# Short vectors load through ScalarE's queue, VectorE makes the gate weights' low parts, and the taps of B and C, the output weights' high parts and their low parts change places

## The chip, the core and the metric

One core of a Trainium2 chip runs the whole kernel: TensorE (PE; its weight loads are listed as PEld), VectorE (DVE), ScalarE (ACT), GpSimd (POOL), SyncE (SP, which here only issues transfers) and 16 DMA engines. The metric is the time of one execution in microseconds (us), the median of several runs; lower is better.

## What is computed

A Mamba-2 mixer followed by a mixture of experts, on 2 sequences of 2048 tokens of 512 channels, all in float32:

```
x  = u + mixer(layernorm(u))          # W_in (2184x512), conv of 4 taps, SSD scan, gate, norm, W_out
x  = x + experts(layernorm(x))        # 12 experts, top 2 of a softmax, capacity 427

mixer:  z, xBC, dt = split(u @ W_in.T)              # z 1024, x 1024, B 64, C 64, dt 8
        xBC = silu(conv4(xBC) + b);  dt = softplus(dt + dt_bias)
        Y   = ssd(x * dt, -exp(A_log) * dt, B, C)   # 8 heads of 128, state 64
        g   = (Y + D * x) * silu(z)
        return (g * rsqrt(mean(g*g) + eps) * norm_w) @ W_out.T
```

## The kernel before

The mixer goes over the tokens in 16 blocks of 256 (`BLOCKS`), alternately from the two sequences. Step `n` of its outer loop (n = 0 to 16, written out in full) does three things interleaved: the *front* of block n (projection, conv, activations), the *back* of block n-1 (decays, states, heads, output projection) and the *end* of block n-2 (residual, second layernorm, gate logits). After it come the experts, which the change leaves alone. Every engine has its own hand-written list of instructions, in program order; they meet through semaphores alone. Nothing plans or reorders.

A float32 product runs on TensorE as three float32r products of high and low parts, so every weight is split once: ScalarE casts the high part (`WH`, `OH`), and the low part (`WL`, `OL`) is the staged weight minus the high one. The projection of a block is 17 *pieces* (`piece`, L437) of 12 matmuls (L401) each: piece 0 is B and C together, 1 to 8 are the heads of x, 9 to 16 the gate z. Two PSUM banks take turns, so piece c waits until ScalarE has emptied piece c-2: `evac(c)` (L710: a copy to the ring `RAW`, L718, and a scaled copy, L726) for c up to 8, `gate_silu` (L740, L744) for the others. `RAW` has four places, so `evac(c)` for c from 4 on waits until the conv of piece c-4 is done.

The conv is VectorE's: `conv` (L1034) copies three columns in (L1040) and out (L1042) and then does the three remaining *taps* (L1050), each a multiply-add of two operands in SBUF. `convs(0)` is B and C (tile `BC`, three taps in a row that depend on each other), `convs(1, 2)` and so on are two heads each (tile `XC`, six taps that alternate between the heads). In a step's back part, VectorE also makes `BD` (`b_decay`, L1112: B from PSUM times a decay; read by the state matmuls, L530) and `CBM` (`cb_mask`, L1128, from PSUM; read by GpSimd's `mix`). GpSimd's work in a step is `spans` (L347: `AH`, then `AL`), four `mix` (L357), a copy of the state, and sums of squares. All its operands are in SBUF.

In the kernel's head, SP issues the loads in one list: u, a table, the weights of B, C and dt, four quarters of the weights of x (L279), then eleven short vectors (L280 to L290: conv weights and biases, norm weights, `a_log` and so on; semaphore `d_small`), then four quarters of the weights of z (L292), two tables, four quarters of the output weights (L297) and the next u. ScalarE waits for `d_small` (L906) before step 0, TensorE before `dt_turn` (L432). In step 0 ScalarE makes the high parts of z between its `evac`s (`gates_high`, L785), GpSimd their low parts (L387, semaphore `g_wz`; the first z piece waits for them), ScalarE the high parts of the output weights after its activation-table load in the second half of the step (`out_high`, L790), and VectorE their low parts (`out_low`, L933: four in step 0 after `fixed`, which readies three small constants, four in step 1). A step's last chain is ScalarE's `u_high` (L810) and VectorE's `u_low` (L985), which the next step's first matmuls (L424) need.

## Time and profile before

| | us |
|---|---|
| median of 3 runs (lowest, highest) | 1170.1 (1168.83, 1170.61) |
| the profiled execution | 1173.14 |
| its span, first to last instruction | 1171.0 |
| PE busy in the span | 1024.1 (87%) |
| DVE busy | 887.5 (76%) |
| ACT busy | 656.0 (56%) |
| POOL busy | 360.7 (31%) |

The span is what the rows and windows of the profile divide; 2.1 us of the profiled execution lie around it. Busy time of TensorE is modelled at its ends (a matmul of 256 columns is listed with 0.28 us, and the next one starts 0.12 us after it), so a wait of TensorE is best read from start to start.

### The profile page before, as it was taken

Reading aid. Unit: us, or ns where it says so; the run is one execution under the profiler, and the core shown is the slowest. Engines: PE = TensorE matmul, PEld = TensorE weight load, DVE = VectorE, ACT = ScalarE, POOL = GpSimd, SP = SyncE. Lnnn points to the kernel's source line nnn. Section 1 sums busy time; section 2 is a strip of 40 time slices with the busy share of each in tenths; the row PEclk is TensorE's granted clock in tenths of the full one; section 3 lists DMA queues with packets and bytes.
Section 4 is the critical chain, followed back from the end, with each engine's and each line's share of the span. In section 5 each row is a group of like instructions: output and inputs, shape, how many; then the busy total and the mean of one; then the engine's idle time right before and its main releaser. Section 6 shows DMA issues by size and latency. Waiting matters only on the chain. (4 is left out here: it accounts for less than half of the span.)

```text
span 1171.0 us, 20871 instructions
## 1 busy us (share of the span) xinstructions
PE 1024.1 (87%) x7476; PEld 916.4 (78%) x7476; DVE 887.5 (76%) x2218; ACT 656.0 (56%) x1605; POOL 360.7 (31%) x274
## 2 busy tenths in 40 slices
PE   5689999999999999999999999999999755787830
PEld 5678989899999989899989989898998545565620
DVE  6787979797979796979797878888786758585530
ACT  5747475656565656665665657565746225464520
POOL 1131313131313131322313131314132210688854
PEclk9889999999999999999999999999999775797775
DMA  8010101010111111110102010202010221799874
GB/s 268 12 36 20 55 20 55 19 55 29 46 36 37 37 37 37 37 46 28 55 20 73 2 72 2 73 1 72 1 55 1 91 50 36 206 201 184 170 93 62
DMA packets 47268, 71.24 MB, mean 61 GB/s; under 512 B 12144, under 2 KB 19056, under 8 KB 47152
## 3 DMA queue, kind: packets, MB, share of 16 engines
q1 hardware_dynamic: 37856, 48.42, 12.8%
q0 software_dynamic: 9312, 21.52, 10.0%
q8 instruction: 58, 0.95, 0.3%
q14 instruction: 42, 0.34, 0.1%
HBM read 42.47 MB, written 28.51 MB: 61 GB/s over the span
## 5 line engine op out<-in xcount | busy, mean ns | idle before, releaser
L401 PE MATMUL bank<-uL,WH 128*128 128x256 f32 x1088 | 323.0, 297 | 20.8 <-ACT XC L726 15.8
L401 PE MATMUL bank<-uH,WL 128*128 128x256 f32 x1088 | 309.2, 284 | 0.0
L401 PE MATMUL bank<-uH,WH 128*128 128x256 f32 x1088 | 308.7, 284 | 0.0
L401 PEld LDWEIGHTS bank<-uL,WH 128*128 128x128 f32 x1088 | 207.9, 191 | 38.7 <-ACT XC L726 18.0
L401 PEld LDWEIGHTS bank<-uH,WL 128*128 128x128 f32 x1088 | 208.2, 191 | 1.3
L401 PEld LDWEIGHTS bank<-uH,WH 128*128 128x128 f32 x1088 | 207.8, 191 | 0.0
L1050 DVE SCALAR_TENSOR_TENSOR XC<-RAW,CW,XC 128x256 f32<-128x256 f32 x384 | 186.9, 553 | 0.0
L718 ACT COPY RAW<-bank 128x256 f32<-128x256 f32 x144 | 54.0, 375 | 167.2 <-DVE XC L1050 70.1
L373 POOL TENSOR_TENSOR XC<-XC 128x512 f32<-128x512 f32 x48 | 62.0, 1292 | 219.0 <-ACT XC L780 216.7
L357 POOL TENSOR_TENSOR M<-M,CBM 128x512 f32<-128x512 f32 x64 | 86.0, 1363 | 68.7 <-ACT M L752 68.7
L593 PE MATMUL bank<-OL,GH 128*128 128x512 f32 x256 | 104.2, 407 | 0.0
L593 PE MATMUL bank<-OH,GH 128*128 128x512 f32 x256 | 101.3, 396 | 0.0
L593 PE MATMUL bank<-OH,GL 128*128 128x512 f32 x256 | 101.2, 395 | 0.0
L744 ACT ACTIVATE SZ<-bank 128x256 f32<-128x256 f32 x128 | 47.9, 374 | 88.6 <-PE bank L401 88.2
L347 POOL TENSOR_TENSOR AH<-A1H,TAB 128x1024 fp32r<-128x1024 f32 x15 | 28.8, 1917 | 207.3 <-PE bank L521 207.3
L1451 POOL DMA_INDIRECT out<-YS,TO x48 | 76.5, 1593 | 29.6 <-issue 18.0
L1171 DVE TENSOR_TENSOR GL<-XC,GH 128x512 fp32r<-128x512 f32 x64 | 44.0, 688 | 53.8 <-ACT GH L776 53.8
L726 ACT ACTIVATE XC<-bank,CB_,CW 128x256 f32<-128x256 f32 x128 | 73.9, 577 | 0.0
L1050 DVE SCALAR_TENSOR_TENSOR BC<-RAW,CW,BC 128x256 f32<-128x256 f32 x48 | 72.2, 1504 | 1.1
L364 POOL COPY S<-SN 128x512 f32<-128x512 f32 x16 | 11.1, 695 | 183.7 <-PE bank L568 183.7
L559 PE MATMUL bank<-M,XD 128*128 128x128 f32 x512 | 64.0, 279 | 2.8 <-POOL M L357 1.8
L559 PEld LDWEIGHTS bank<-M,XD 128*128 128x128 f32 x512 | 61.3, 195 | 3.2 <-POOL M L357 2.0
(233 smaller groups left out, 2266.2 us busy)
## 6 DMA issues: line engine op xcount, KB each, us to landing
U<-u SPq DMA_DIRECT2D x16, 512.0 KB, 3.7
X<-u SPq DMA_DIRECT2D x16, 512.0 KB, 3.7
out<-X SPq DMA_DIRECT2D x16, 512.0 KB, 2.8
normed<-XN SPq DMA_DIRECT2D x16, 512.0 KB, 2.8
W<-w SPq DMA_DIRECT2D x12, 256.0 KB, 3.9
W<-w SPq DMA_DIRECT2D x24, 128.0 KB, 4.7
XC<-w_in SPq DMA_DIRECT2D x2, 512.0 KB, 6.3
XD<-w_in SPq DMA_DIRECT2D x2, 512.0 KB, 8.0
```

The source lines that it names most:

```text
L347: pool.tensor_tensor(part, src[:, q * HEADS:(q + 1) * HEADS].bitcast(F32).rearrange("p (h o) -> p h o", o=1).to_broadcast([P, HEADS, P]), ...
L357: pool.tensor_tensor(part, part, CBM[:, s // 2, :].rearrange("p (o l) -> p o l", o=1).to_broadcast([P, 4, P]), ALU.mult).then_inc(g_m, 1)
L373: pool.tensor_tensor(XC[b][:, two(0), :], XC[b][:, two(0), :], XC[b][:, two(g), :], ALU.add).then_inc(g_part, 1)
L401: mm = nc.tensor.matmul(out, w[:, c, wcols], x[:, c, ucols], start=k == 0, stop=k == 3 * DC - 1)
L559: nc.tensor.matmul(HB[s][:, k * BT + q * P:k * BT + (q + 1) * P], XD[:, q, h * P:(h + 1) * P], M[:, q, h, :], start=k == 0 and q == 0, sto ...
L593: mm = nc.tensor.matmul(LB[q][:, :], x[g % 2][:, k, t], w[:, h, :], start=g == 0 and k == 0 and i == 0, stop=g == 3 and k == 1 and i == 2)
L718: nc.scalar.copy(RAW[:, ring(c), 3:3 + BT], src).then_inc(a_raw, 1)
L726: nc.scalar.activation(dst, src, ACT.Identity, bias=CB_[:, c:c + 1], scale=CW[:, c, 3:4]).then_inc(a_piece, 1)
L744: nc.scalar.activation(SZ[:, GATE[k], :], IP[(NX + k + 1) % 2][:, 0:BT], ACT.Silu).then_inc(a_piece, 1)
L1050: op = nc.vector.scalar_tensor_tensor(dst, RAW[:, ring(c), k:k + BT], CW[:, c, k:k + 1], dst, ALU.mult, ALU.add)
L1171: nc.vector.tensor_tensor(GL[g % 2][:, :, :], XC[b][:, two(g), :], GH[g % 2][:, :, :].bitcast(F32), ALU.subtract).then_inc(v_gl, 1)
L1451: pool.indirect_dma_start(out_d, bass.IndirectOffsetOnAxis(ap=TO[r][0:WIDTH[q], q:q + 1], axis=0), YS[r][0:WIDTH[q], q, :], None, compute_ ...
```

## The change

Six things move. The eleven loads of short vectors leave SP's list and stand first in ScalarE's, ahead of its first table load. GpSimd no longer makes the low parts of z: VectorE does (`gates_low`), two of them before step 0 and two between the convs of step 0. ScalarE makes two high parts of z before step 0 and the other two after `evac(0)` and `evac(1)` instead of after `evac(2)` to `evac(5)`. Five of the eight high parts of the output weights move ahead, to behind `evac(4)` to `evac(8)`. In step 0, `fixed` and the four `out_low` go behind `x_steps` (`XD`, L1066). And in every step `convs(0)` goes ahead of `b_decay` and `cb_mask`.

```diff
--- before.py
+++ after.py
@@ -184,8 +184,8 @@
 
         d_const, d_small, d_rest, d_late, d_side, v_side = (sem(x) for x in "d_const d_small d_rest d_late d_side v_side".split())
         d_wx, d_wz = ([sem(f"{x}{c}") for c in range(DC)] for x in ("d_wx", "d_wz"))
-        a_wd, v_wd, a_wx, v_wx, a_wz, g_wz, a_wo, v_wo, a_neg, v_fix = (
-            sem(x) for x in "a_wd v_wd a_wx v_wx a_wz g_wz a_wo v_wo a_neg v_fix".split())
+        a_wd, v_wd, a_wx, v_wx, a_wz, v_wz, a_wo, v_wo, a_neg, v_fix = (
+            sem(x) for x in "a_wd v_wd a_wx v_wx a_wz v_wz a_wo v_wo a_neg v_fix".split())
 
         p_dt, p_dtt, p_piece, p_xt, p_gt, p_gate, p_btr, p_cb = (sem(f"p_{x}") for x in "dt dtt piece xt gt gate btr cb".split())
         p_seg, p_ecs, p_st, p_y, p_ut, p_ss, p_out = (sem(f"p_{x}") for x in "seg ecs st y ut ss out".split())
@@ -277,17 +277,6 @@
             sp.dma_start(stage_rest, w_in[:, 2 * DI:PROJ].rearrange("(c p) n -> p c n", p=P)).then_inc(d_rest, 16)
             for c in range(DC):
                 sp.dma_start(stage_x[c], w_in[c * P:(c + 1) * P, DI:2 * DI]).then_inc(d_wx[c], 16)
-            sp.dma_start(CW[:, 1:NX, :], conv_w[0:DI, :].rearrange("(h p) t -> p h t", p=P)).then_inc(d_small, 16)
-            sp.dma_start(CW[:, 0, :], conv_w[DI:DI + P, :]).then_inc(d_small, 16)
-            with nc.allow_non_contiguous_dma(reason="short vectors, once"):
-                sp.dma_start(CB_[:, 1:NX], conv_b[0:DI].rearrange("(h p) -> p h", p=P)).then_inc(d_small, 16)
-                sp.dma_start(CB_[:, 0:1], conv_b[DI:DI + P].rearrange("(p o) -> p o", o=1)).then_inc(d_small, 16)
-                sp.dma_start(NW[:, :], norm_w.rearrange("(h p) -> p h", p=P)).then_inc(d_small, 16)
-            for t, src in ((AN, a_log), (DSK, d_skip), (DTB, dt_b)):
-                sp.dma_start(t[:, :], src.rearrange("(o h) -> o h", o=1).to_broadcast([P, HEADS])).then_inc(d_small, 16)
-            sp.dma_start(SEL[:, :], table[:, C_SEL:C_SEL + HEADS]).then_inc(d_small, 16)
-            sp.dma_start(REVS[:, :], table[:, C_LIST + L_REV:C_LIST + L_REV + EXPERTS]).then_inc(d_small, 16)
-            sp.dma_start(GW[:, :, :], gate.rearrange("(c p) e -> p c e", p=P)).then_inc(d_small, 16)
             for c in range(DC):
                 sp.dma_start(stage_z[c], w_in[c * P:(c + 1) * P, 0:DI]).then_inc(d_wz[c], 16)
             sp.dma_start(stage_pack, table[:, C_PACK:C_PACK + 4 * P]).then_inc(d_late, 16)
@@ -382,9 +371,6 @@
                 squares(n, b)
 
 
-            for c in range(DC):
-                pool.wait_ge(a_wz, c + 1)
-                pool.tensor_tensor(WL[:, c, 0:DI], stage_z[c], WH[:, c, 0:DI].bitcast(F32), ALU.subtract).then_inc(g_wz, 1)
             pool.wait_ge(d_const, 16)
             for n in range(BLOCKS):
                 both(n, n % 2)
@@ -441,7 +427,7 @@
                 if known(n) and n == 0 and c == 1:
                     pe.wait_ge(v_wx, 1 + DC)
                 if known(n) and n == 0 and c == NX:
-                    pe.wait_ge(g_wz, DC)
+                    pe.wait_ge(v_wz, DC)
                 if c == 1:
                     pe.wait_ge(a_dtr, n + 1)
                 elif not (known(n) and n == 0 and c == 0):
@@ -671,6 +657,18 @@
 
         @block.scalar
         def _(act):
+
+            act.dma_start(CW[:, 1:NX, :], conv_w[0:DI, :].rearrange("(h p) t -> p h t", p=P)).then_inc(d_small, 16)
+            act.dma_start(CW[:, 0, :], conv_w[DI:DI + P, :]).then_inc(d_small, 16)
+            with nc.allow_non_contiguous_dma(reason="short vectors, once"):
+                act.dma_start(CB_[:, 1:NX], conv_b[0:DI].rearrange("(h p) -> p h", p=P)).then_inc(d_small, 16)
+                act.dma_start(CB_[:, 0:1], conv_b[DI:DI + P].rearrange("(p o) -> p o", o=1)).then_inc(d_small, 16)
+                act.dma_start(NW[:, :], norm_w.rearrange("(h p) -> p h", p=P)).then_inc(d_small, 16)
+            for t, src in ((AN, a_log), (DSK, d_skip), (DTB, dt_b)):
+                act.dma_start(t[:, :], src.rearrange("(o h) -> o h", o=1).to_broadcast([P, HEADS])).then_inc(d_small, 16)
+            act.dma_start(SEL[:, :], table[:, C_SEL:C_SEL + HEADS]).then_inc(d_small, 16)
+            act.dma_start(REVS[:, :], table[:, C_LIST + L_REV:C_LIST + L_REV + EXPERTS]).then_inc(d_small, 16)
+            act.dma_start(GW[:, :, :], gate.rearrange("(c p) e -> p c e", p=P)).then_inc(d_small, 16)
             nc.scalar.preload_act_table_set(EXP_LN)
 
             def root(k, n):
@@ -817,8 +815,10 @@
                     if front:
                         for k in which:
                             evac(n, b, k)
-                            if known(n) and n == 0 and 2 <= k < 2 + DC:
-                                gates_high(k - 2)
+                            if known(n) and n == 0 and k < 2:
+                                gates_high(k + 2)
+                            if known(n) and n == 0 and k >= RING:
+                                out_high(k - RING)
 
                 if end:
                     root(1, n - 2)
@@ -868,7 +868,7 @@
                     for k in (2 * g, 2 * g + 1):
                         if front and g:
                             gate_silu(n, b, k)
-                        if known(n) and n == 0:
+                        if known(n) and n == 0 and k >= 5:
                             out_high(k)
                     if front and g == 1:
                         silu(n, b, 7)
@@ -903,6 +903,8 @@
                 nc.scalar.copy(WH[:, c, DI:2 * DI], stage_x[c]).then_inc(a_wx, 1)
                 if c == 0:
                     u_high(0)
+            gates_high(0)
+            gates_high(1)
             act.wait_ge(d_small, SMALL)
 
             nc.scalar.activation(AN[:, :], AN[:, :], ACT.Exp).then_inc(a_neg, 1)
@@ -969,6 +971,10 @@
 
             def stage2(n):
                 return 4 * min(n + 4, BLOCKS) + 4 * n
+
+            def gates_low(c):
+                dve.wait_ge(a_wz, c + 1)
+                nc.vector.tensor_tensor(WL[:, c, 0:DI], stage_z[c], WH[:, c, 0:DI].bitcast(F32), ALU.subtract).then_inc(v_wz, 1)
 
             def norm1_stats(n):
                 dve.wait_ge(d_u, (n + 1) * 16)
@@ -1220,11 +1226,17 @@
                     c_decay(m, c)
                 if end and front:
                     norm2(n - 2)
+
+
+                convs(0)
+                if n == 0:
+                    gates_low(2)
                 if back:
                     b_decay(m, c)
                     cb_mask(m)
-                convs(0)
                 convs(1, 2)
+                if n == 0:
+                    gates_low(3)
                 if back and front:
                     carry(m, c, 0)
                 if end and front:
@@ -1257,17 +1269,17 @@
                     low_part(m, c, 1)
                 if front:
                     soft_b(n, b)
+                if front:
+                    x_steps(n, b, 0)
+                if back:
+                    gated(m, c, 3)
+                    low_part(m, c, 2)
+                if front:
+                    x_steps(n, b, 1)
                 if known(n) and n == 0:
                     fixed()
                     for h in range(HEADS // 2):
                         out_low(h)
-                if front:
-                    x_steps(n, b, 0)
-                if back:
-                    gated(m, c, 3)
-                    low_part(m, c, 2)
-                if front:
-                    x_steps(n, b, 1)
                 if back:
                     low_part(m, c, 3)
                 if not front:
@@ -1298,6 +1310,8 @@
                 nc.vector.tensor_tensor(WL[:, c, DI:2 * DI], stage_x[c], WH[:, c, DI:2 * DI].bitcast(F32), ALU.subtract).then_inc(v_wx, 1)
                 if c == 0:
                     u_low(0)
+            gates_low(0)
+            gates_low(1)
             dve.wait_ge(d_small, SMALL)
             dve.wait_ge(d_const, 16)
             dve.wait_ge(a_neg, 1)
```

VectorE's list in the back part of step 2, and alike in steps 1 and 3 to 15. Before (`RS` is the end of the norm of block n-2, `BC` are the taps of B and C):

```order
L949 SCALAR_TENSOR_TENSOR RS<-MVb,RS 128x2
L1116 TENSOR_TENSOR BD<-bank,ESUF 128x512 x2
L1131 TENSOR_TENSOR CBM<-bank,TAB 128x128 x2
L1040 COPY RAW<-TAIL 128x3
L1042 COPY TAIL<-RAW 128x3
L1050 SCALAR_TENSOR_TENSOR BC<-RAW,CW,BC 128x256 x3
L1040 COPY RAW<-TAIL 128x2x3
L1042 COPY TAIL<-RAW 128x6
L1050 SCALAR_TENSOR_TENSOR XC<-RAW,CW,XC 128x256 x6
```

and now, at the same place of VectorE's list:

```order
L951 SCALAR_TENSOR_TENSOR RS<-MVb,RS 128x2
L1046 COPY RAW<-TAIL 128x3
L1048 COPY TAIL<-RAW 128x3
L1056 SCALAR_TENSOR_TENSOR BC<-RAW,CW,BC 128x256 x3
L1122 TENSOR_TENSOR BD<-bank,ESUF 128x512 x2
L1137 TENSOR_TENSOR CBM<-bank,TAB 128x128 x2
L1046 COPY RAW<-TAIL 128x2x3
L1048 COPY TAIL<-RAW 128x6
L1056 SCALAR_TENSOR_TENSOR XC<-RAW,CW,XC 128x256 x6
```

The five instructions of `convs(0)` pass the four of `b_decay` and `cb_mask`; nothing else moves there.

VectorE's list from the last low parts of x to the second pair of convs of step 0. Before (`WL` from `XD` are low parts of x, `TV` is the work on dt):

```order
L1298 TENSOR_TENSOR WL<-XD,WH 128x1024 x2
L995 TENSOR_TENSOR TV<-bank,DTB 128x16
L998 SCALAR_TENSOR_TENSOR TV<-TV 128x16
L1003 TENSOR_SCALAR TV<-TV 128x16
L1040 COPY RAW<-TAIL 128x3
L1042 COPY TAIL<-RAW 128x3
L1050 SCALAR_TENSOR_TENSOR BC<-RAW,CW,BC 128x256 x3
L1040 COPY RAW<-TAIL 128x2x3
L1042 COPY TAIL<-RAW 128x6
L1050 SCALAR_TENSOR_TENSOR XC<-RAW,CW,XC 128x256 x6
```

and now (`WL` from `SZ`, `XN` and `M` are the low parts of z):

```order
L1310 TENSOR_TENSOR WL<-XD,WH 128x1024 x2
L977 TENSOR_TENSOR WL<-SZ,WH 128x1024 x2
L1001 TENSOR_TENSOR TV<-bank,DTB 128x16
...
L1056 SCALAR_TENSOR_TENSOR BC<-RAW,CW,BC 128x256 x3
L977 TENSOR_TENSOR WL<-XN,WH 128x1024
L1046 COPY RAW<-TAIL 128x2x3
L1048 COPY TAIL<-RAW 128x6
L1056 SCALAR_TENSOR_TENSOR XC<-RAW,CW,XC 128x256 x6
L977 TENSOR_TENSOR WL<-M,WH 128x1024
```

Four instructions have come in: two ahead of the work on dt, one behind the taps of B and C, one behind the taps of the first two heads.

ScalarE's list from its start. Before:

```order
L674 ACT_TABLE_LOAD
L679 ACTIVATE RS<-RS 128x2
L681 ACTIVATE RS<-RS 128x2
L695 ACTIVATE U<-U,RS 128x512 x2
L899 CAST WD<-M 128x4x8
```

and now:

```order
L661 DMA CW<-conv_w 128x8x4
L662 DMA CW<-conv_w 128x4
L664 DMA CB_<-conv_b 128x8x1
L665 DMA CB_<-conv_b 128x1
L666 DMA NW<-norm_w 128x8x1
...
L671 DMA GW<-gate 128x4x12
L672 ACT_TABLE_LOAD
L677 ACTIVATE RS<-RS 128x2
L679 ACTIVATE RS<-RS 128x2
L693 ACTIVATE U<-U,RS 128x512 x2
```

Eleven transfers are now issued ahead of the table load and of the norm of the first block, which TensorE's first matmul needs.

## Rows read from the trace of the kernel before

**Rows 1.** Window of step 2: us; each engine's busy us (instructions); granted TensorE clock; DMA.

```profile
119.57:175.71 56.14, 55.40 (x439) 50.73 (x438) 46.97 (x119) 34.67 (x87) 14.33 (x11) 1.00 0.12 39
```

**Rows 2.** TensorE's waits in steps 2 to 15: us in total, times, longest.

```profile
PE bank L401 <- ACT XC L726: 6.1, 14, 0.7
PE bank L401 <- ACT SZ L744: 4.1, 11, 0.4
```

**Rows 3.** Timeline of TensorE in step 2: start, us, instruction, idle before.

```profile
131.09 0.55 PE L530 MATMUL bank<-XD,BD 128*64 128x128 f32 x6
...
136.96 0.39 PE L521 MATMUL bank<-AL,lowR 128*128 128x512 f32 x1
137.73 0.39 PE L401 MATMUL bank<-uL,WH 128*128 128x256 f32 x1 [0.38 <-ACT XC L726]
...
149.77 0.39 PE L401 MATMUL bank<-uL,WH 128*128 128x256 f32 x1 [0.36 <-ACT SZ L744]
```

**Rows 4.** Timeline of VectorE in step 2.

```profile
128.28 1.29 DVE L1116 TENSOR_TENSOR BD<-bank,ESUF 128x512 f32<-128x512 f32 x2
...
130.07 1.75 DVE L1042 COPY TAIL<-RAW 128x3 f32<-128x3 f32 x1
131.73 5.02 DVE L1050 SCALAR_TENSOR_TENSOR BC<-RAW,CW,BC 128x256 f32<-128x256 f32 x3
136.68 0.16 DVE L1040 COPY RAW<-TAIL 128x6 f32<-128x6 f32 x1
...
136.95 2.46 DVE L1050 SCALAR_TENSOR_TENSOR XC<-RAW,CW,XC 128x256 f32<-128x256 f32 x6
```

**Rows 5.** Timeline of GpSimd in step 2.

```profile
129.89 1.91 POOL L347 TENSOR_TENSOR AH<-A1H,TAB 128x1024 fp32r<-128x1024 f32 x1 [11.93 <-PE bank L521]
...
133.61 2.86 POOL L357 TENSOR_TENSOR M<-M,CBM 128x512 f32<-128x512 f32 x2
```

**Rows 6.** Timeline of ScalarE in step 2, evac(5).

```profile
139.10 0.37 ACT L718 COPY RAW<-bank 128x256 f32<-128x256 f32 x1 [1.42 <-DVE XC L1050]
```

**Rows 7.** VectorE's line 1066 in the whole span: ns min/median/max.

```profile
L1066 DVE TENSOR_TENSOR XD<-bank,DT x64: 678/686/693, 51.8 to 898.9; 128x512 f32<-128x512 f32 x64
```

**Rows 8.** Timeline of VectorE in the head and step 0.

```profile
13.64 1.21 DVE L1298 TENSOR_TENSOR WL<-XC,WH 128x1024 fp32r<-128x1024 f32 x1
...
20.11 1.52 DVE L1050 SCALAR_TENSOR_TENSOR BC<-RAW,CW,BC 128x256 f32<-128x256 f32 x3
...
23.03 8.89 DVE L1050 SCALAR_TENSOR_TENSOR XC<-RAW,CW,XC 128x256 f32<-128x256 f32 x6
31.85 2.35 DVE L1040 COPY RAW<-TAIL 128x6 f32<-128x6 f32 x1
...
48.53 1.46 DVE L933 SCALAR_TENSOR_TENSOR OL<-X,NW,OH 128x512 fp32r<-128x512 f32 x2
...
54.27 1.29 DVE L1066 TENSOR_TENSOR XD<-bank,DT 128x512 f32<-128x512 f32 x2 [1.19 <-PE bank L463]
```

**Rows 9.** Timeline of ScalarE in the head and step 0.

```profile
6.72 0.20 ACT L679 ACTIVATE RS<-RS 128x2 f32<-128x2 f32 x1 [4.69 <-DVE RS L962]
...
16.98 0.21 ACT L908 ACTIVATE AN<-AN 128x8 f32<-128x8 f32 x1 [1.75 <-DMA GW<-gate]
...
40.45 1.28 ACT L732 ACT_TABLE_LOAD   x1
...
45.51 1.33 ACT L790 ACTIVATE OH<-XC,NW 128x512 fp32r<-128x512 f32 x2
```

**Rows 10.** Timeline of SP's queue: start, us that the issue took, transfer.

```profile
4.22 0.44 SPq L280 DMA_DIRECT2D CW<-conv_w  x1
...
9.11 2.79 SPq L284 DMA_DIRECT2D CB_<-conv_b  x1
11.94 0.43 SPq L285 DMA_DIRECT2D NW<-norm_w  x1
...
15.42 0.98 SPq L292 DMA_DIRECT2D SZ<-w_in  x2
```

**Rows 11.** DMA view: KB, us from issue to landing; the last output weights.

```profile
BD<-w_out SPq DMA_DIRECT2D x1, 512.0 KB, 10.8
```

More of the change, by code:

```diff
@@ L1259, in step @@
                     soft_b(n, b)
-                if known(n) and n == 0:
-                    fixed()
-                    for h in range(HEADS // 2):
-                        out_low(h)
                 if front:
@@ L1270, in step @@
                     x_steps(n, b, 1)
+                if known(n) and n == 0:
+                    fixed()
+                    for h in range(HEADS // 2):
+                        out_low(h)
                 if back:
```

## The prediction, made before the changed kernel was run

> **What bounds the kernel now.** I read the windows by step first, then TensorE's waits, then the timelines of the engines around each wait. In the repeated steps TensorE is the bound: of the 56.14 us of step 2 it is busy for 55.40, VectorE for 46.97, at a granted clock of 1.00 [rows 1]. What it does not use are two waits in a step. The first is ahead of piece 6, which waits for `evac(4)`: from 136.96 to 137.73 two starts lie 0.77 apart, where a matmul of 512 columns is followed after about 0.23, so 0.54 is lost. The second is ahead of piece 11, for `gate_silu(0)`; the profile lists 0.36 of idle time, and with the modelled end of the matmul before it (0.28 listed, 0.12 to the next start) 0.52 is lost [rows 3]. In steps 2 to 15 the first comes 14 times, the second 11 times [rows 2]: 14 x 0.54 + 11 x 0.52 = 13.3 us.
>
> Both are late because of VectorE. The three taps of B and C take 5.02 us in step 2 and 1.52 in step 0 [rows 4, 8]. Beside them GpSimd runs `AH`, `AL` and two `mix` without a pause, from 129.89 to 136.47 [rows 5]. A tap has both operands in SBUF; one copy takes 1.75 [rows 4]. The pattern is that VectorE gets one such instruction through at the end of each one of GpSimd's: the second copy behind `AH`, then a tap behind `AL` and behind each `mix`. The instruction `XD`, which reads PSUM, takes between 678 and 693 ns in all 64 cases, whatever GpSimd does [rows 7].
>
> The kernel's head and step 0 are bound otherwise: TensorE waits there for a chain of VectorE's convs and ScalarE's `evac`s, and GpSimd's low parts of z do to the taps of the first heads what `AH` does later: six take 8.89 instead of 2.46 [rows 8, 4].
>
> **The change part by part.**
>
> *The taps of B and C go first (steps 2 to 15).* VectorE is free for them at 128.28 [rows 4], the data has been there for long. Two copies take 0.27 (136.68 to 136.95 [rows 4]), three dependent taps alone 1.52 [rows 8], the third of which, 0.48 long, starts 1.04 behind the first: at 129.59, that is 0.30 before GpSimd's `AH` at 129.89 [rows 5]. So all three pass, and `AH` waits until about 130.07. `BD` (1.29 for two [rows 4]) and `CBM` follow while `AH` runs. Their rows lie ahead of GpSimd's in this trace, so what GpSimd does to them isn't shown; the nearest row is `XD`, which reads PSUM too and is never held [rows 7]: I take no delay (the other end, a hold behind `AH`, is a rival's price below). Then the same four places behind GpSimd's four instructions go to two copies and two taps of heads 0 and 1. Behind the last `mix` four taps are left, where before two copies and six taps were: 0.27 + 2 x 0.40 (the pitch of six in 2.46 [rows 4]) = 1.07 less, minus some 0.13 because GpSimd itself starts later, so 0.94 earlier. `evac(5)`, which starts when the conv of piece 1 is done (139.10 [rows 6]), comes 0.94 earlier and with it `mix` 2 and 3, the next convs, `evac(7)` and `gate_silu(0)`.
>
> For TensorE: the first wait goes entirely, as the conv of B and C is done microseconds before it is asked for. What is late next is `BD`: both its halves end at about 131.3, and TensorE's state matmuls, which read them, started at 131.09 [rows 3], so they start at about 131.38, 0.29 late (between 0.2 and 0.4, by the hand-over between engines). At the second wait TensorE is then 0.54 - 0.29 = 0.25 earlier than before, `gate_silu(0)` 0.94, against a wait of 0.52: that goes too. In all: 13.3 - 14 x 0.29 = 9.2 us gained, at the ends 13.3 (`BD` in time) and 0 (rival D). Step 1 has the same collision with GpSimd starting later; I put 0.4 there, an estimate by the same count.
>
> *Low parts of z on VectorE, output weights moved (step 0).* GpSimd no longer holds VectorE: 8.89 - 2.46 = 6.4 for the taps and 2.35 - 0.16 = 2.2 for a copy [rows 8, 4], 8.6 in all. VectorE does four low parts instead, 1.21 each, as the same shape takes there [rows 8]. Two fall ahead of step 0, largely in the 1.75 in which ScalarE waits for the short vectors [rows 9], and the third partly in VectorE's pause before the next convs; together they let the convs of heads 0 and 1 start about 1.1 later. The fourth stands in the way with 1.2. So the chain is 8.6 - 2.3 = 6.3 ahead behind the second pair of convs. Two high parts (0.62 each, two in 1.33 [rows 9]) now stand between it and ScalarE's table load at 40.45 [rows 9], which comes 5.0 earlier; behind it five high parts are gone, 3.1: ScalarE's side of the step's end comes 8.1 earlier. VectorE's side is a little later: the four low parts of the output weights (0.73 each [rows 8]) and the three constants, about 3.5 together, now stand behind the second `XD` (54.27 [rows 8]), which I estimate 6.7 earlier, since the z pieces ahead of it on TensorE follow less quickly than the table load. That costs 0.4. Gain: 7.7. Where SP is free of the short vectors, 11.2 us earlier (4.22 to 15.42 [rows 10]), z and the output weights land early enough for all this.
>
> *Short vectors through ScalarE.* Eleven issues and the table load (1.28 [rows 9]) must be done before the norm of the first block, which ScalarE took up at 6.72 [rows 9], and on which TensorE's first matmul hangs. The lower end: 11 x 0.43 as the quick ones took [rows 10], begun within the first microsecond, plus 1.28: about 6.8, no delay to speak of (0.1). The upper end: the 11.2 that SP spent on them: 13.2, about 6.5 late. Some of SP's issues were long (one 2.79), all while large loads stood ahead in the same queue; one of the same shape as another, at 11.94, took 0.43 when these were through [rows 10]. On ScalarE's queue nothing large stands ahead, but short vectors alone can fill it. I take 2.0, nearer the quick rows.
>
> A rule weighs against this edit. Rows first: on SP's queue the vectors ran behind the weights of x and landed at 16.98, when ScalarE resumed [rows 9]. The Trainium skill (DMA: Bandwidth & Descriptors, "Issuing engines are not separate DMA queues") says that transfers issued by different engines run on the same 16 DMA engines, so that issuing from several "will only save the time on the sequencer"; by it the head would gain SP's time alone, and the vectors would take turns with the large loads. No row here has a transfer issued by ScalarE. What that would give is rival B.
>
> **The sum.** 9.2 + 0.4 + 7.7 - 2.0 = 15.3 us. The profiled execution of before took 1173.1, so it would take 1157.8. It lies 3.0 above the median of 1170.1; from the median I forecast **1154.8 us**. The experts behind are only moved ahead.
>
> **The rivals.** About 0.2% (2.3 us) is what a measurement of this kernel can tell from no change.
>
> *B: the short vectors hold the start.* If DMA engines serve ScalarE's queue and SP's in turn, thousands of small pieces are done only when the large loads are. The latest bound: the eight loads of z and output weights took from 15.42 to 20.25 + 10.8 = 31.05 [rows 10, 11], 15.6; begun behind the weights of x, which were through when the queue gave way at 11.9, they end at 27.5. ScalarE will want the vectors at about 18, so they are up to 9.5 late in place of my 2.0. For it: many small pieces. Against: they are few bytes. Then 1154.8 + 7.5 = 1162.3.
>
> *C, slower: GpSimd gets in before the third tap of B and C.* The margin is 0.30 us; from there on it decides. The tap then waits for `AH` (1.91 [rows 5]), `BD` behind it ends at about 133.3, and the state matmuls start 2.3 later in each of 14 steps: 32.2 - 13.3 = 18.9 lost, 6.1 gained in the rest, 1170.1 + 12.8 = 1183. The same price holds if `BD` is held by `AH`. For it: the margin is small. Against: start times in the steps repeat to some hundredths, and `XD` is not held.
>
> *D: VectorE wins nothing in the middle steps.* If GpSimd's four instructions let none of the copies and taps of heads 0 and 1 through, `evac(5)` comes as before and the second wait takes all back. Then only the head counts: 1170.1 - 6.1 = 1164. Against: in step 2 one got through behind each [rows 4, 5].
>
> **How the numbers follow.** My case 0.60, B 0.20, D 0.08, C 0.10, no effect at all 0.02. My case alone spans 1149 (no wait for `BD`, no delay of the start) to 1159 (a start 6.5 late). To reach 8 in 10 the range goes on to 1165, which takes in most of B and D; it leaves out C. Faster by over 0.2%: 0.86, within 0.2%: 0.03, slower: 0.11.
>
> **What would show it.** Right: in steps 2 to 15 the taps of B and C take 1.5 and end ahead of `AH`; TensorE has a wait of some 0.3 ahead of the state matmuls and none ahead of pieces 6 and 11; the step lasts about 55.4. In step 0 six taps take 2.5 and the table load stands some 3 us earlier than 40.45. ScalarE's first activation comes at about 8.7. Wrong: taps of B and C that last until `AH` is over, or a first activation after 13, or ScalarE idle for the short vectors past 20.

## The result, and the profile after

The changed kernel takes 1156.9 us (median of 4 runs, 1155.48 to 1158.48) where the kernel before took 1170.3 beside it: a ratio of 0.989, 95% interval 0.987 to 0.991, so 13.3 us less. The profiled executions are 17.7 apart (spans of 1171.0 and 1153.3); the one of before (1173.14) took longer than its four timed runs and the one of after (1155.48) is the lowest of its four, so the windows below, with the experts behind them, add up to 17.7.

First the windows of the kernel before, then of the changed one, cut at the start of step 0, of step 1, of step 2, of step 15 and of the experts (a window's left end is where the step starts) (us; busy us and instructions of TensorE, its weight loads, VectorE, ScalarE, GpSimd; granted clock; DMA share and GB/s):

```profile
13.87:61.39 47.52, 34.31 (x240) 32.39 (x241) 35.82 (x77) 33.90 (x80) 9.97 (x4) 0.92 0.36 120
61.39:119.57 58.18, 55.79 (x413) 50.38 (x413) 47.17 (x110) 31.67 (x80) 14.59 (x11) 0.95 0.05 19
119.57:851.60 732.03, 722.53 (x5671) 662.16 (x5671) 609.23 (x1542) 451.58 (x1131) 187.06 (x143) 1.00 0.11 38
851.60:971.30 119.70, 92.30 (x650) 81.26 (x650) 85.91 (x227) 47.45 (x115) 29.38 (x22) 0.86 0.18 53
...
288.04:345.06 57.02, 56.63 (x439) 52.08 (x439) 46.95 (x119) 35.03 (x87) 14.58 (x11) 0.97 0.12 38
```

```profile
24.34:63.89 39.55, 33.02 (x240) 31.71 (x241) 31.51 (x81) 33.88 (x80) 0.00 (x0) 0.96 0.21 73
63.89:120.32 56.43, 54.55 (x413) 49.16 (x414) 46.60 (x110) 31.82 (x80) 14.49 (x11) 0.97 0.07 24
120.32:837.91 717.59, 714.16 (x5670) 660.15 (x5670) 593.32 (x1542) 453.04 (x1131) 188.00 (x143) 1.00 0.11 39
837.91:955.10 117.19, 90.60 (x650) 80.04 (x650) 84.69 (x227) 47.52 (x115) 29.14 (x22) 0.87 0.18 54
...
120.32:175.52 55.20, 54.94 (x439) 50.78 (x439) 45.79 (x119) 34.85 (x87) 14.47 (x11) 1.00 0.11 39
```

Read downwards: step 0 starts 10.5 later (24.34 against 13.87), is 8.0 shorter, step 1 is 1.7 shorter, the thirteen steps 2 to 14 together are 14.4 shorter, steps 15 and 16 another 2.5. The experts behind, which nothing changed, took 199.7 in one execution and 198.2 in the other. So the steps together gained more than the start lost. Before, two middle steps were longer than the others at a lower granted clock (57.02 and 56.99, each 0.97 on average: 3.4 us of it at 0.50); after, each is 55.20 at 1.00.

**The middle steps.** TensorE's only wait that the profile lists in steps 2 to 15 (us in total, times, longest):

```profile
PE bank L516 <- DVE BD L1122: 3.7, 14, 0.3
```

Both waits of [rows 2] are gone, and the new one is in front of the state matmuls. VectorE in step 2, GpSimd below it:

```profile
129.31 1.52 DVE L1056 SCALAR_TENSOR_TENSOR BC<-RAW,CW,BC 128x256 f32<-128x256 f32 x3
130.74 1.28 DVE L1122 TENSOR_TENSOR BD<-bank,ESUF 128x512 f32<-128x512 f32 x2
...
132.65 1.82 DVE L1048 COPY TAIL<-RAW 128x6 f32<-128x6 f32 x1
134.38 4.58 DVE L1056 SCALAR_TENSOR_TENSOR XC<-RAW,CW,XC 128x256 f32<-128x256 f32 x6
```

```profile
130.63 1.95 POOL L336 TENSOR_TENSOR AH<-A1H,TAB 128x1024 fp32r<-128x1024 f32 x1 [11.93 <-PE bank L507]
132.54 1.89 POOL L336 TENSOR_TENSOR AL<-A1L,TAB 128x1024 fp32r<-128x1024 f32 x1
```

The taps of B and C take 1.52 instead of 5.02 [rows 4]; the third starts at 130.34, 0.29 before `AH`. `BD` takes 1.28 beside `AH`, so it is not held. The second copy (1.82) waits for `AL` to end, and the six taps of heads 0 and 1 take 4.58: two of them are held, and four pass freely. The Trainium skill (SBUF — State Buffer, "Who interferes with whom") has it that a VectorE instruction with two inputs in SBUF contends with a GpSimd instruction that reads SBUF, and one with at most one such input, outside certain modes, does not; the taps and `BD`, which reads PSUM, agree; the copies, which have one such input and are held, would have to be in such a mode, which no row shows.

TensorE in step 2, the last matmul of piece 4 and the state matmuls:

```profile
131.63 0.28 PE L387 MATMUL bank<-uH,WH 128*128 128x256 f32 x1
132.17 1.09 PE L516 MATMUL bank<-XD,BD 128*64 128x128 f32 x16 [0.26 <-DVE BD L1122]
```

The two starts lie 0.54 apart, 0.33 more than at this place in the kernel before: that is what the new wait costs.

**The head.** ScalarE's queue and its first work, then an issue of SP in the same time, then VectorE:

```profile
2.41 2.14 ACTq L665 DMA_DIRECT2D CB_<-conv_b  x1
5.10 6.94 ACTq L668 DMA_DIRECT2D AN<-a_log  x1
...
15.40 0.46 ACTq L671 DMA_DIRECT2D GW<-gate  x1
15.89 1.28 ACT L672 ACT_TABLE_LOAD   x1 [15.89 <-issue]
17.18 0.20 ACT L677 ACTIVATE RS<-RS 128x2 f32<-128x2 f32 x1
```

```profile
7.25 0.44 SPq L283 DMA_DIRECT2D SN<-table  x1
```

```profile
17.65 0.16 DVE L942 TENSOR_TENSOR RS<-RS 128x2 f32<-128x2 f32 x1 [10.77 <-ACT RS L679]
```

The eleven issues hold ScalarE from 0.75 to 15.86. Two are long, 2.14 and 6.94, and while the longer one stands, SP issues a load in 0.44. The norm of block 0 begins at 17.18 instead of 6.72 [rows 9], and VectorE and TensorE wait for it.

VectorE in step 0 (the first six taps of x), and ScalarE's table load behind `evac(8)`:

```profile
33.93 2.46 DVE L1056 SCALAR_TENSOR_TENSOR XC<-RAW,CW,XC 128x256 f32<-128x256 f32 x6
```

```profile
45.29 1.28 ACT L730 ACT_TABLE_LOAD   x1
```

The six taps take 2.46 instead of 8.89 [rows 8], as GpSimd is idle here. The table load comes 4.84 later than at 40.45 [rows 9], so of the 10.5 lost at the start 5.6 were made up by then.

### The profile page after: what moved, and what is told of

Same layout as the page of the kernel before. It is cut to its first block and busy times, and to the rows that moved or that the text cites. A ratio compares the mean times of both kernels' runs of the same rounds, so it can differ in the third digit from the quotient of the medians.

```text
span 1153.3 us, 20871 instructions
## 1 busy us (share of the span) xinstructions
PE 1010.7 (88%) x7476; PEld 910.3 (79%) x7476; DVE 865.7 (75%) x2222; ACT 657.7 (57%) x1605; POOL 349.7 (30%) x270
## 3 DMA queue, kind: packets, MB, share of 16 engines
q10 hardware_dynamic: 4656, 0.07, 0.2%
## 5 line engine op out<-in xcount | busy, mean ns | idle before, releaser
L387 PE MATMUL bank<-uL,WH 128*128 128x256 f32 x1088 | 318.1, 292 | 4.7 <-ACT XC L724 3.7
L1056 DVE SCALAR_TENSOR_TENSOR XC<-RAW,CW,XC 128x256 f32<-128x256 f32 x384 | 211.1, 615 | 0.0
L353 POOL COPY S<-SN 128x512 f32<-128x512 f32 x16 | 13.5, 844 | 184.0 <-PE bank L554 184.0
L1167 DVE SCALAR_TENSOR_TENSOR XC<-XC,DSK,bank 128x256 f32<-128x256 f32 x128 | 55.4, 474 | 16.0 <-PE bank L554 16.0
```

Source lines behind the costliest of these rows:

```text
L387: mm = nc.tensor.matmul(out, w[:, c, wcols], x[:, c, ucols], start=k == 0, stop=k == 3 * DC - 1)
L1056: op = nc.vector.scalar_tensor_tensor(dst, RAW[:, ring(c), k:k + BT], CW[:, c, k:k + 1], dst, ALU.mult, ALU.add)
L1167: op = nc.vector.scalar_tensor_tensor(XC[b][:, h, :], XC[b][:, h, :], DSK[:, h:h + 1], HB[g][:, k * BT:(k + 1) * BT], ALU.mult, ALU.add)
```

## The experiments

Each is the median of five executions (runs 6 and 11: of twelve) beside the kernel before, whose median was 1171.2, 1170.5 and 1169.8 in the three groups (runs 1 to 4, 5 to 8, 9 to 11).

**1. The short vectors back on SP's queue, behind z.** The rest of the change stays.

```diff
-            act.dma_start(CW[:, 1:NX, :], conv_w[0:DI, :].rearrange("(h p) t -> p h t", p=P)).then_inc(d_small, 16)
...
             for c in range(DC):
                 sp.dma_start(stage_z[c], w_in[c * P:(c + 1) * P, 0:DI]).then_inc(d_wz[c], 16)
+            sp.dma_start(CW[:, 1:NX, :], conv_w[0:DI, :].rearrange("(h p) t -> p h t", p=P)).then_inc(d_small, 16)
...
```

> The changed kernel, with the eleven short vectors back in SP's list, behind the four loads of z. Issue theory (ScalarE starts 10.5 us late because its own issues take 15.1): ScalarE's first activation comes at about 6.7 again instead of 17.18 and TensorE's first projection of dt at about 13.9 instead of 24.34. The vectors land at about 20, so ScalarE waits some 2 to 3 for them ahead of step 0, and step 1 begins at 54 to 57 instead of 63.89: 1156.9 - 7 to - 10.5 gives 1146.5 to 1150. Landing theory (it is the late landing of the vectors, up to 20.5, or that of the weights, that sets the head, whichever queue they are on): step 1 begins at 61 or later and the time is 1154 to 1157.

Measured: 1152.0, ratio 0.984 (0.9825 to 0.985). ScalarE and SP:

```profile
6.64 0.20 ACT L677 ACTIVATE RS<-RS 128x2 f32<-128x2 f32 x1 [4.61 <-DVE RS L964]
...
21.46 0.21 ACT L910 ACTIVATE AN<-AN 128x8 f32<-128x8 f32 x1 [4.41 <-DMA GW<-gate]
```

```profile
6.93 6.05 SPq L283 DMA_DIRECT2D CW<-conv_w  x1
```

ScalarE's start is back at 6.64 and step 0 begins at 13.79. So the issues were what made it late. But now ScalarE waits 4.41 for the last vector ahead of step 0, step 0 lasts 46.1, and step 1 begins at 59.92, 4.0 earlier than in the changed kernel and not 7 to 10. Both theories hold a part: the issues cost the start, and the landing takes most of it back here. SP is held for 6.05 by a vector too. No engine's own work stands behind it, but the other vectors do: the last is issued at 19.28, and it is the one that ScalarE waits for.

**2. The queue alone.** The kernel before, its eleven issues moved to the head of ScalarE's list.

```diff
-            sp.dma_start(CW[:, 1:NX, :], conv_w[0:DI, :].rearrange("(h p) t -> p h t", p=P)).then_inc(d_small, 16)
...
+            act.dma_start(CW[:, 1:NX, :], conv_w[0:DI, :].rearrange("(h p) t -> p h t", p=P)).then_inc(d_small, 16)
...
```

> The kernel before, with the short vectors moved to ScalarE's queue and nothing else. Issue theory: first activation at about 17.2, TensorE's first projection of dt at about 24.3, and step 0 as long as before (47.5): 1170.3 + 10.5 = 1180.8. Rival (SP, free 11.2 earlier, brings the weights of z forward, GpSimd is through with their low parts before the taps come, and step 0 shrinks by up to 8): 1172 to 1176. If the queue costs only what was forecast (2.0) and helps z: 1165 to 1172.

Measured: 1182.8, ratio 1.010 (1.009 to 1.012): 11.6 slower. Step 0 begins at 24.70 and lasts 47.1, hardly less than before. An earlier z by itself helps nothing, since GpSimd still holds the taps of step 0 (8.87 for the first six). The issue theory's number (1180.8) was 2 short.

**3. The taps of B and C alone.** The kernel before, with one line moved.

```diff
+                convs(0)
                 if back:
                     b_decay(m, c)
                     cb_mask(m)
-                convs(0)
                 convs(1, 2)
```

> The kernel before, with the taps of B and C ahead of BD and CBM and nothing else. Taps theory: the two waits of TensorE in the middle steps go, 0.33 in front of the state matmuls comes, each step lasts 55.20, and the dips of the granted clock at 306 and 644 go too, since they fell behind those waits: 13 steps give 14.4, step 15 another 0.9: 1155 (1154 to 1156). Clock theory (the dips belong to something else, and vanish in the changed kernel because its head is different): steps of 55.20, but the dips stay: about 1157 to 1158. The size forecast before (9.2 and 0.4 for step 1): 1160.7.

Measured: 1153.0, ratio 0.985 (0.983 to 0.986): faster than the whole change. Steps 2 to 14 as one window, and TensorE's wait in them and in step 15:

```profile
118.86:836.51 717.65, 714.12 (x5670) 660.26 (x5670) 593.21 (x1542) 452.62 (x1131) 187.86 (x143) 1.00 0.11 39
```

```profile
PE bank L530 <- DVE BD L1116: 3.8, 14, 0.4
```

The thirteen steps take 717.65, as in the changed kernel (717.59), at a clock of 1.00. The head is that of before (step 1 begins at 61.23). So the whole gain of the middle steps, the dips of the clock included, belongs to this move; the clock theory falls.

**4. The transposes ahead of the state matmuls**, in the changed kernel, to hide the 0.33.

```diff
+                if end and front:
+                    gate_turn(n - 2)
                 if back:
                     states(m, 0)
-                if end and front:
-                    gate_turn(n - 2)
```

> The changed kernel, with TensorE's eight transposes of the normed rows (gate_turn) ahead of the first state matmuls instead of behind them. If BD is really what the state matmuls wait for (0.33 in each middle step: they start at 132.17 where 131.84 would do), the 0.85 of the transposes covers it: steps of 54.87 instead of 55.20, 14 x 0.33 = 4.6 less: 1152.3. Rival (the wait moves: the transposes need XN, whose second half ends at 131.84, some 0.02 before TensorE would take them, and the state matmuls and the carry come 0.5 later): 1156 to 1158.

Measured: 1155.7 (1152.6 to 1158.0), ratio 0.987 (0.985 to 0.989), not to be told from the changed kernel's 1156.9. A middle step and TensorE around the place:

```profile
122.15:177.25 55.10, 55.10 (x438) 50.78 (x438) 45.75 (x119) 34.63 (x87) 14.44 (x11) 1.00 0.12 40
```

```profile
133.46 0.28 PE L387 MATMUL bank<-uH,WH 128*128 128x256 f32 x1
133.72 1.09 PE L461 MATMUL bank<-TAB,XN 128*128 128x128 f32 x8
134.75 0.33 PE L516 MATMUL bank<-XD,BD 128*64 128x128 f32 x2
```

The profile lists no wait for `BD` any more, but the step is only 0.10 shorter. From the last matmul of piece 4 to the first of piece 5, with the state matmuls and the transposes between them, it is 2.08 in the kernel before, 2.41 in the changed kernel and 2.31 here. So most of the 0.33 is still lost, now around the transposes: they start 0.26 behind the matmul, and 1.03 pass from their start to the state matmuls, where 0.85 passed from their start to what follows them in the changed kernel. `XN`, which they read, is done at 133.67, 0.05 before they start. That fits the rival; the profile lists no wait there.

**5. The vectors on GpSimd's queue**, all eleven at the head of its list, in the changed kernel, where GpSimd has nothing else to do before step 1.

```diff
-            act.dma_start(CW[:, 1:NX, :], conv_w[0:DI, :].rearrange("(h p) t -> p h t", p=P)).then_inc(d_small, 16)
...
+            pool.dma_start(CW[:, 1:NX, :], conv_w[0:DI, :].rearrange("(h p) t -> p h t", p=P)).then_inc(d_small, 16)
...
```

> The changed kernel, with the eleven short vectors issued by GpSimd, which has nothing else to do before step 1. Issue theory: ScalarE's first activation at 6.7 as before; the vectors still share the DMA engines with the large loads and land at about 20, so it should look like the kernel with the vectors behind z on SP's queue: step 1 at 58 to 60.5, 1150 to 1153. Rival (GpSimd's issues are slower, or get in VectorE's way in the head): vectors after 24, 1155 or more.

Measured: 1147.1, ratio 0.980 (0.978 to 0.982), better than expected: step 0 lasts 43.17 and step 1 begins at 56.97. GpSimd's issues (first and last), ScalarE, and how the queue's packets are counted (packets, MB, share of 16 engines) here and, below, on ScalarE's queue in the changed kernel:

```profile
1.32 1.11 POOL L374 DMA_DIRECT2D CW<-conv_w  x1 [0.86 <-POOLq L1815]
...
7.97 0.80 POOL L384 DMA_DIRECT2D GW<-gate  x1
```

```profile
14.25 1.05 ACT L903 CAST WH<-XD 128x1024 fp32r<-128x1024 f32 x1 [0.98 <-DMA XD<-w_in]
15.91 1.05 ACT L903 CAST WH<-XD 128x1024 fp32r<-128x1024 f32 x1 [0.61 <-DMA XD<-w_in]
...
19.15 0.20 ACT L910 ACTIVATE AN<-AN 128x8 f32<-128x8 f32 x1
```

```profile
q0 software_dynamic: 352, 0.07, 4.8%
```

```profile
q10 hardware_dynamic: 4656, 0.07, 8.6%
```

The same bytes are 352 packets from GpSimd and 4656 from ScalarE, no issue takes over 1.11, and the last vector lands at 15.7 (7.97 + 7.7). The expectation that they would land at 20 was wrong. The price is that the weights of x come later: ScalarE waits 0.98 and 0.61 for the last two of them, where it waited for none before.

**6. The edits of step 0 alone.** The kernel before with the low parts of z on VectorE and the parts of the output weights moved; the vectors stay on SP ahead of z.

```diff
-                pool.wait_ge(a_wz, c + 1)
-                pool.tensor_tensor(WL[:, c, 0:DI], stage_z[c], WH[:, c, 0:DI].bitcast(F32), ALU.subtract).then_inc(g_wz, 1)
...
+            gates_high(0)
+            gates_high(1)
             act.wait_ge(d_small, SMALL)
...
+            gates_low(0)
+            gates_low(1)
             dve.wait_ge(d_small, SMALL)
```

> The kernel before, with the edits of step 0 alone (low parts of z on VectorE, high parts and low parts of the output weights moved); the vectors stay on SP's queue ahead of z, the taps of B and C behind BD and CBM. If the three parts of the change simply add up: -14.3 (all) - 11.6 (queue) + 18.2 (taps) = -7.7 against 1171.2: 1163.5, with step 0 at 39.6 to 40. Rival (the parts need each other: z lands at 19.3 and 20.9 here, and the two high parts of z stand ahead of step 0 on ScalarE, which was free at 16.98): AN some 5 late, step 0 gains 3 only: 1168.

Measured: 1170.1, ratio 0.9995 (0.9986 to 1.0005): nothing. ScalarE ahead of step 0:

```profile
19.74 1.04 ACT L783 CAST WH<-SZ 128x1024 fp32r<-128x1024 f32 x1 [4.67 <-DMA SZ<-w_in]
22.36 0.20 ACT L910 ACTIVATE AN<-AN 128x8 f32<-128x8 f32 x1
```

`AN` comes 5.4 later than at 16.98 [rows 9], behind two high parts that wait for z. Step 0 lasts 47.1. The edits give what they take, as long as z stands behind the vectors in the queue: the parts of this change don't add up (+11.6, -18.2 and 0 give -6.6; together they gave -13.3).

**7. Only the light vectors on ScalarE's queue.** Seven of 128 pieces each; the four of 512 and 1024 pieces (`CW` and `CB_` of x, `NW`, `GW`) on SP behind z.

```diff
-            act.dma_start(CW[:, 1:NX, :], conv_w[0:DI, :].rearrange("(h p) t -> p h t", p=P)).then_inc(d_small, 16)
+            sp.dma_start(CW[:, 1:NX, :], conv_w[0:DI, :].rearrange("(h p) t -> p h t", p=P)).then_inc(d_small, 16)
...
```

> The changed kernel, but ScalarE issues only the seven vectors of 128 pieces each (896 pieces); the four of 512 and 1024 pieces (CW of x, CB_ of x, NW, GW) go behind z in SP's list. Piece theory (an issue is held when the queue is full of pieces: it was the fourth issue, behind 2176 pieces, that first took over 2 us): all seven issues take some 0.5, the table load ends at about 5.6, the first activation comes at 6.7, no issue over 1. Rival (ScalarE's issues are held by the large loads on the same DMA engines, whatever their number of pieces): at least one issue of over 2 and a first activation after 9. Time by the first: the vectors land at about 19, step 1 at 57 to 59, 1149 to 1151; by the second 1153 or more.

Measured: 1150.3, ratio 0.984 (0.982 to 0.986). ScalarE and SP:

```profile
4.14 1.28 ACT L673 ACT_TABLE_LOAD   x1 [4.14 <-issue]
6.61 0.20 ACT L678 ACTIVATE RS<-RS 128x2 f32<-128x2 f32 x1 [1.19 <-DVE RS L965]
```

```profile
7.50 6.76 SPq L284 DMA_DIRECT2D CB_<-conv_b  x1
14.30 3.33 SPq L285 DMA_DIRECT2D NW<-norm_w  x1
```

The seven issues take 0.44 to 0.48 each beside the same large loads, and ScalarE is not late. The long issues have moved to SP with the vectors of many pieces. This is the piece theory's outcome. ScalarE waits 3.06 for the last vector ahead of step 0, and step 1 begins at 57.62.

**8. The vectors split by need.** Five light ones on ScalarE's queue, `CW` and `CB_` of x on SP's ahead of z, the four of later need behind z with a semaphore of their own (`d_small`; the first seven count on `d_first`).

```diff
+            sp.dma_start(CW[:, 1:NX, :], conv_w[0:DI, :].rearrange("(h p) t -> p h t", p=P)).then_inc(d_first, 16)
...
             for c in range(DC):
                 sp.dma_start(stage_z[c], w_in[c * P:(c + 1) * P, 0:DI]).then_inc(d_wz[c], 16)
...
+                sp.dma_start(NW[:, :], norm_w.rearrange("(h p) -> p h", p=P)).then_inc(d_small, 16)
...
-            act.wait_ge(d_small, SMALL)
+            act.wait_ge(d_first, FIRST)
```

> The changed kernel, with the vectors split by when they are needed: five light ones of the first need on ScalarE's queue, CW and CB_ of x on SP's between the weights of x and of z, and the four of later need behind z, with a semaphore of their own. The first seven should land at about 14, ScalarE goes on to the exp of AN without a wait at about 17, and TensorE's dt_turn comes at about 17.5 where it came at 21.97 with all vectors behind z. If the vectors' landing is what held step 0 there: step 1 at 55 to 56.5, 1147 to 1149. Rival (step 0 is bound by VectorE's convs and the high parts by then): step 1 at 58 or later, 1150 to 1152.

Measured: 1147.5, ratio 0.981 (0.979 to 0.983). Step 1 begins at 57.94, not at 55 to 56.5. `AN` comes at 18.74 with no wait for a vector in front of it; what ScalarE waits for is now z itself (1.49, then 0.20), which came behind `CB_` on SP's queue (SP was held for 6.93 over the first two quarters). So the time came out as expected, but not by an earlier step 1: that begins 0.3 later than in run 7. Of the two profiled executions this one is 2.3 shorter, and it wins 2.6 from step 15 on, where the kernels do the same.

**9. The low parts of the output weights behind `u_low`**, on top of run 5.

```diff
                 if front and more:
                     u_low(n + 1)
+                if known(n) and n == 0:
+                    fixed()
+                    for h in range(HEADS // 2):
+                        out_low(h)
```

(and these lines away from behind `x_steps`)

> The kernel with the vectors on GpSimd's queue, and in step 0 the three constants and the four low parts of the output weights behind the low part of the next u (u_low) instead of ahead of it. Theory: the 2.6 of TensorE's wait at the end of step 0 (as in the changed kernel: last transposes at 61.26, first projection of step 1 at 63.89) is this block of 3.7 on VectorE: step 0 shrinks from 43.2 to about 40.6. Step 1 may give some of it back, as its first transposes wait for the constants and ScalarE's second evac for the low parts: 1147.1 - 2.6 = 1144.5 at best, 1147 if all comes back. Rival (ScalarE's side of the end of step 0, the spans and the last gates, is as late): no change of step 0.

Measured: 1147.7, ratio 0.981 (0.979 to 0.983), as run 5. VectorE and TensorE at the end of step 0, and the window of step 1:

```profile
54.98 1.29 DVE L991 TENSOR_TENSOR uL<-bank,uH 128x512 fp32r<-128x512 f32 x2 [3.37 <-ACT uH L808]
```

```profile
56.37 0.30 PE L421 MATMUL bank<-uL,WD 128*16 128x256 f32 x1 [2.33 <-issue]
```

```profile
56.37:113.95 57.58, 54.83 (x412) 49.28 (x413) 49.65 (x117) 31.52 (x80) 14.44 (x11) 0.97 0.07 24
```

The theory fell: VectorE now stands idle for 3.37 and waits for ScalarE's `uH`, and TensorE's wait is as long as it was. Step 0 is 0.5 shorter (42.63), step 1 is 1.1 longer (57.58 against 56.46).

**10. What helped, in one kernel.** The first seven vectors on GpSimd's queue at once, the other four there when z is in, with the edits of runs 4 and 9.

```diff
+            pool.dma_start(CW[:, 1:NX, :], conv_w[0:DI, :].rearrange("(h p) t -> p h t", p=P)).then_inc(d_first, 16)
...
+            pool.wait_ge(d_wz[DC - 1], 16)
+                pool.dma_start(NW[:, :], norm_w.rearrange("(h p) -> p h", p=P)).then_inc(d_small, 16)
...
```

> All that helped, in one kernel: the first seven vectors on GpSimd's queue at once, the four of later need only when z is in, the low parts of the output weights behind u_low, and gate_turn ahead of the state matmuls. Fewer small pieces beside the weights of x (2690 instead of 4608) should bring these in some 1.5 earlier than with all on GpSimd's queue at once, so step 1 at about 53 (56.97 - 2.6 - 1.5), steps of 55.10: 1141 to 1144. Rival: what is won ahead of step 1 comes back there: 1145 to 1147.

Measured: 1145.6 (1142.4 to 1147.2), ratio 0.979 (0.977 to 0.982). Step 0 lasts 41.2, step 1 57.7, the middle steps 55.10. It is the shortest median of all; its runs overlap with those of run 5 (1143.4 to 1147.9), so the two are not told apart. Part of what step 0 won came back in step 1, as in run 9. By the shapes the pieces are 2688 instead of 4480, not 4608.

**11. The taps back.** The changed kernel with `convs(0)` behind `cb_mask` again.

```diff
+                if back:
+                    b_decay(m, c)
+                    cb_mask(m)
                 convs(0)
                 if n == 0:
                     gates_low(2)
-                if back:
-                    b_decay(m, c)
-                    cb_mask(m)
                 convs(1, 2)
```

> The changed kernel with the taps of B and C back behind BD and CBM; the queue and the edits of step 0 stay. If the taps are worth in it what they are worth alone (18.2) and head and middle steps don't touch: 1156.9 + 18.2 = 1175.1, slower than before, with steps of 56.15 and dips of the granted clock in some of them. Then the queue and step 0 together cost 4 to 5 us. Rival (the head's edits gain by themselves, as forecast 5.7): 1164 to 1166.

Measured: 1172.2, ratio 1.0025 (1.001 to 1.004): a little slower than before. The first of TensorE's waits in the middle steps, and a window of one step:

```profile
PE bank L387 <- ACT XC L724: 5.8, 14, 0.7
```

```profile
120.42:176.55 56.13, 55.35 (x439) 50.70 (x439) 46.97 (x119) 34.70 (x87) 14.35 (x11) 1.00 0.11 39
```

The old waits are back (the second one, 4.3 in 11 times, too). All that makes the change a gain is the one line of run 3; the queue and step 0 together cost 2.5, not the 4 to 5 of a plain sum. This kernel and that of run 2 differ by the edits of step 0 alone: 2.5 slower than before against 11.6, so beside the queue on ScalarE those edits, worth nothing in run 6, are worth 9.1.

## Why the prediction came out, and where it was wrong

The time was forecast as 1154.8 and is 1156.9, within the range. Two terms were off by several us, in opposite directions (the late start by 8.5, the middle steps by over 5). That the sum came so near is luck.

**The middle steps: the mechanism as forecast, the size too small.** The three taps pass ahead of `AH` with a margin of 0.29 (0.30 forecast), `BD` is not held, the copies and taps of heads 0 and 1 take the places behind GpSimd's instructions, the waits ahead of pieces 6 and 11 go, and the new wait for `BD` costs 0.33 (0.29 forecast, between 0.2 and 0.4). The term was 9.2 for steps 2 to 15; steps 2 to 14 alone gave 14.4, and run 3 shows that all of it is this move. From start to start TensorE gained 0.53 at piece 6 and 0.52 at piece 11 in step 2, and 0.11 and 0.10 at the matmul behind each, minus 0.33 for `BD`: 0.94 in this step, and 0.91 to 0.97 in ten of the thirteen. The forecast had 0.54 + 0.52 - 0.29 = 0.77; the matmuls behind the waits were left out. The other three steps gained more. 13 x 0.95 = 12.4 leaves 2.1, and 1.7 of it are the two steps that had run partly at a lower granted clock (57.02 and 56.99 in place of 56.15), 0.4 a step of 56.51 at 1.00, whose wait ahead of piece 6 was longer.

The forecast had no term for the clock. In the four traces with the taps behind `BD` (the kernel before, runs 2, 6 and 11) steps 2 to 14 have seven such falls, each to 0.50 (1.2 of 2.4 GHz) for 3.4 us, and each begins 18.1 to 18.4 us into its step, where TensorE resumes after the wait ahead of piece 6 (18.2 in step 2). In the nine traces with the taps first there is none. So the falls go with the wait, and run 3 and run 11, which move the taps ahead and back, take them away and bring them back; but most steps have the wait and no fall, so what decides is not shown.

**Step 1: 0.4 forecast, 1.75 measured.** The taps are worth 0.55 of it (56.98 in run 11 against 56.43), near the forecast. The other 1.2 comes in runs 2, 6 and 11 alike (57.0 in each), which alter the head and not the taps, and it goes with the granted clock: 0.97 in step 1 in these three and in the changed kernel, 0.95 in the kernel before and in run 3, which keep the old head. A middle step at 0.97 was 0.85 longer than one at 1.00, so as an estimate most of the 1.2 is the clock's. Why it stood lower for longer in step 1 with the old head is not shown.

**Step 0: 7.7 forecast, 8.0 measured, and right for a lesser reason than it seems.** The taps take 2.5, and GpSimd no longer holds them, as forecast. But the working started from a step 0 that begins when it did, with z and the output weights there in time. Where it does begin then, it is shorter by 4.4 (43.17, run 5), 1.4 (46.13, run 1) or 0.4 (run 6), and ScalarE waits 1.8, 4.4 and 5.3 for loads. In the changed kernel step 0 began 10.5 late and waited for no load. So it was in run 2, with the old step 0: 47.1, against 39.3 in run 11, which adds these edits alone. The edits are worth the 7.7 once everything has landed, and the late start gave them that: the size is right by luck. The granted clock of step 0 differs too (0.92 before and in run 5, 0.93 in run 2, 0.89 in runs 1 and 6, 0.96 in the changed kernel and run 11); its share is not separated. The table load was to come some 3 us earlier than 40.45 and came 4.8 later.

**ScalarE's late start: the step that failed.** It said that the eleven issues would cost ScalarE 2.0, "nearer the quick rows", since nothing large stands ahead on its queue, with 6.5 as the upper end. They cost 10.5, beyond that end: the first activation at 17.18 was one of the named signs of a wrong forecast. The sentence that short vectors alone can fill the queue was the right one, and got too little weight: the issues of 2.79 and the like [rows 10] were put down to the large loads ahead. The runs show that large loads alone do not do it: in the changed kernel SP issues its last two in this stretch, at 6.77 and 7.25, in 0.44 each behind eleven loads of 128 KB and more. By the shapes the eleven vectors are 4480 pieces (the queue has 4656 packets). The first long issue comes behind 2176 of them on ScalarE's queue (`CW` of x, `CW` of B and C, `CB_` of x: 1024 + 128 + 1024), and the 6.94 behind 3328; on SP the long ones stand right behind vectors of 1024 pieces (6.05 in run 1, 6.76 in run 7), while the seven light ones take 0.45 each beside the same large loads (run 7). The number of pieces is no limit by itself: 1024 were enough on SP's queue, behind large loads, and not on ScalarE's (0.62); what the loads add is not separated. It was not a turn at one shared issuer either: SP issued in 0.44 while ScalarE was held. The Trainium skill (Perfetto Trace Analysis, "DMA Instruction — HWDGE (DVE, Sync)") says that the recorded time of such an issue ends when its descriptors have been generated and the sequencer is free for the next instruction, and that there may be more of them than fit in the descriptor buffer; the trace agrees in that ScalarE starts its next instruction at 12.07, when the 6.94 are over, and shows no buffer.

**The rivals.** B's mechanism was there and its effect was not: the vectors did take turns with the large loads and landed until 20.5 (`GW`, issued at 15.40, took 5.1), but ScalarE was so late itself that it never waited for them. It did in runs 1 and 7 (4.41 and 3.06), where vectors came through SP behind z. The rule of the Trainium skill that was set against the edit (DMA: Bandwidth & Descriptors, "Issuing engines are not separate DMA queues") came out in its first half, the interleaving; that the time saved on the sequencer is "usually small relative to the DMA itself" did not fit here, where 15.1 us of a sequencer moved to the engine that the start hangs on. C did not happen: the margin of 0.29 held, as the wait for `BD` is no longer than 0.3 in any of 14 steps. D did not: both waits are gone.

## What to carry to other kernels

Who issues a transfer is a choice of who may be held: count the pieces of the transfers, not the bytes, and keep those of many pieces off the queue of an engine whose first work is on the path; here the idle GpSimd took 10 us less than ScalarE (run 5), and light vectors on ScalarE with heavy ones on SP did as well (run 8). Where two engines hold each other up in SBUF, let the dependent instructions with two SBUF operands run while the other engine is still idle: moving one line did that here, and was worth more than the whole change. Parts of a change that share a queue don't add up, so a part that tests as nothing (run 6) can be worth 9 us beside another (runs 2 and 11), and a part that tests as a loss (run 2) can hide in a gain.

## What the runs showed of the hardware

The same eleven vectors, 0.07 MB, are 4656 packets through ScalarE's queue and 352 through GpSimd's, and the eleven issues take 15.1 us there and 7.5 here. An issue of 4 KB took 6.94 us on ScalarE and 6.76 on SP behind vectors of 1024 pieces; that of `a_log`, the one of 6.94, took 0.46 in run 7. Two-operand SBUF instructions on VectorE took 2.46 for six with GpSimd idle, 4.58 with GpSimd done after the second, and 8.89 [rows 8] beside it nearly all the time. TensorE's granted clock fell to 0.50 for 3.4 us in the middle steps of four traces, each time where it resumed after the longer of two waits, and in none of nine without that wait.
